# The last stage of a token tower on one core: two norms, a filter and eight experts, reworked by halves of the tokens

**Profiler page.** How to read it: one execution, slowest core, us unless ns; L and a number is a source line. 1 busy time by engine, 2 the same in 40 slices (tenths; PEclk the granted TensorE clock), 3 DMA queues, 4 the chain that set the end, 5 groups by cost and what they waited for, 6 DMA issues and landing times.

```text
span 570.3 us, 8384 instructions
## 1 busy us (share of the span) xinstructions
PE 545.0 (96%) x2076; PEld 315.6 (55%) x2076; DVE 437.7 (77%) x1532; ACT 378.8 (66%) x867; POOL 446.4 (78%) x349
## 2 busy tenths in 40 slices
PE   4899799999999999999999999999999999899995
PEld 3557455655565555556565655565665555645431
DVE  3359699889989998998999899889878676464412
ACT  3433587868787788788686877887886877420322
POOL 5810899999999999999999999999999997200000
PEclk9975799999999999999999999999999999899878
DMA  7003898999999988888999889989889870200000
GB/s 236 1 2 115 302 311 282 303 306 304 277 278 279 316 280 283 305 288 284 275 308 280 272 296 312 274 278 301 285 294 281 275 228 2 92 2 0 0 1 14
DMA packets 49441, 125.79 MB, mean 221 GB/s; under 512 B 5696, under 2 KB 6416, under 8 KB 49264
## 3 DMA queue, kind: packets, MB, share of 16 engines
q1 hardware_dynamic: 49104, 124.96, 68.5%
q10 hardware_dynamic: 288, 0.30, 0.2%
HBM read 123.43 MB, written 1.80 MB: 220 GB/s over the span
## 4 chain that ended last, share of the span: by engine, by line
PE 79%; DVE 13%; ACT 4%; issue 2%; POOL 1%; DMA 1%; DVEq 0%; SPq 0%; ACTq 0%; POOLq 0%
PE ps L1395 53%; DVE rings L1048 4%; PE ps L1519 3%; PE ps L1236 2%; PE ps L1306 2%; PE ps L1427 1%; PE ps L1424 1%; PE ps L1554 1%; PE ps L1571 1%; PE ps L1435 1%; ACT ps L747 1%; PE ps L1411 1%; PE ps L1456 1%; PE ps L1343 1%; DVE zbc L348 1%
## 5 line engine op out<-in xcount | busy, mean ns | idle before, releaser
L540 POOL TENSOR_TENSOR rings<-sp_sb,s0t 128x770 f32<-128x770 f32 x256 | 420.2, 1705 | 21.4 <-ACT s0t L668 20.9
L1395 PE MATMUL ps<-rings,tab_sb 128*128 128x384 f32 (+1 forms) x1024 | 360.9, 498 | 3.7 <-issue 3.2
L747 ACT ACTIVATE ps<-rings,eps_sb 128x384 f32<-128x384 f32 (+1 forms) x512 | 278.6, 576 | 85.3 <-DVE rings L1048 75.1
L1048 DVE SCALAR_TENSOR_TENSOR rings<-rings,ps 128x384 f32<-128x384 f32 (+1 forms) x512 | 260.4, 550 | 50.6 <-ACT ps L747 43.0
L1395 PEld LDWEIGHTS ps<-rings,tab_sb 128*128 128x128 f32 x1024 | 183.7, 190 | 138.6 <-DVE rings L1048 34.5
L1236 PE MATMUL ps<-const_sb 128*128 128x384 f32 x60 | 27.0, 593 | 0.0
L788 ACT ACTIVATE sp_sb<-ps,bn 128x772 f32<-128x772 f32 x8 | 8.0, 994 | 17.8 <-PE ps L1554 11.9
L1188 DVE TENSOR_TENSOR sp_sb<-sp_sb 128x772 f32<-128x772 f32 x4 | 3.8, 962 | 20.2 <-ACT sp_sb L788 15.2
L940 DVE MATCH_REPLACE8 zbc<-zbc,kv 128x64 f32<-128x64 f32 x96 | 19.1, 207 | 0.0
L1236 PEld LDWEIGHTS ps<-const_sb 128*128 128x128 f32 x60 | 12.7, 226 | 10.0 <-issue 5.7
L1306 PE MATMUL ps<-m_sb,x 64*128 64x256 f32 x48 | 18.1, 526 | 0.0
(11 more groups left out here) (278 smaller groups left out, 548.1 us busy)
## 6 DMA issues: line engine op xcount, KB each, us to landing
sp_sb<-s1d SPq DMA_DIRECT2D x256, 385.0 KB, 4.6
tab_sb<-in_table SPq DMA_DIRECT2D x64, 256.0 KB, 4.8
zbc<-zd SPq DMA_DIRECT2D x8, 384.5 KB, 6.0
s1d<-s0t SPq DMA_DIRECT2D x4, 385.0 KB, 5.5
s0t<-in_moe_w SPq DMA_DIRECT2D x1, 1280.0 KB, 5.5
zbc<-in_pkw SPq DMA_DIRECT2D x1, 256.0 KB, 4.5
wqo_sb<-in_wqo SPq DMA_DIRECT2D x1, 256.0 KB, 4.7
const_sb<-in_const ACTq DMA_DIRECT2D x1, 224.5 KB, 4.4
```

The lines of the kernel that those rows point to most:

```text
L540: tt(d_sb[:, c % ND], sp_sb[:, c % NS], s0r[:, h % 2], ALU.add).then_inc(s.dp_ready, 1)
L747: nc.scalar.activation(ps[:, a, 0:hi - lo], d_sb[:, c % ND, lo:hi], ACT.Exp, bias=eps_sb[:, 2:3]).then_inc(s.e_ready, 1)
L1048: nc.vector.scalar_tensor_tensor(w_sb[:, c % NW, lo:hi], d_sb[:, c % ND, lo:hi], 0.0, ps[:, a, 0:hi - lo], ALU.is_ge, ALU.mult).then_inc(s ...
L1395: last = mm(ps[:, 4 + a, 0:hi - lo], tab_sb[:, c // GRP, c % GRP], w_sb[:, c % NW, lo:hi], start=(c == 0), stop=(c == 2 * CH - 1))
```

**Starting point.**

- time before, median of 3 runs: 571.89 us (571.22 to 574.11)
- the profiled execution: 572.15 us, span 570.3 us
- mean granted TensorE clock: 0.96 of full
- busy share of the span: PE 96%, POOL 78%, DVE 77%, ACT 66%
- end of the loop: VectorE reads the last gathered sums at: 484.42 us

**Task.**

```python
h = tokens(x)                                             # 4 batches x 193 tokens x 64 features
h = h + ssm(_layernorm(h))
h = h + pk_attention(_layernorm(h))                       # 8 heads, keys and values gathered by product keys
h = h + _L1_attn_ref(_layernorm(h), W1, W2, bias, memory_weights)
h = h + _L1_ffn_ref(_layernorm(h), Wr, br, W1, b1, g1, ..., Wo, bo)

def _layernorm(x, axis=-1, eps=1e-05):
    m = jnp.mean(x, axis=axis, keepdims=True)
    v = jnp.var(x, axis=axis, keepdims=True)
    return (x - m) / jnp.sqrt(v + eps)

def _L1_attn_ref(input_data, W1, W2, bias, memory_weights):   # a filter of 40 taps over time
    m = memory_weights.shape[0] - 1
    total = jnp.sum(input_data, axis=1, keepdims=True)
    for l in range(1, m + 1):
        shifted = jnp.pad(input_data[:, :T - l], ((0, 0), (l, 0), (0, 0)))
        h_hatt = h_hatt + memory_weights[l] * shifted
        win = win + shifted
    h_hatt = h_hatt + memory_weights[0] * (total - win)
    return input_data @ W1 + h_hatt @ W2 + bias

def _L1_ffn_ref(x, ...):                                  # 8 experts, 64 wide
    w = jax.nn.softmax(jnp.mean(x, axis=0) @ Wr + br, axis=-1)
    h = jax.nn.relu(_bn(jnp.einsum('bfd,edh->bfeh', x, W1) + b1, g1, be1, m1, v1))
    h = jax.nn.relu(_bn(jnp.einsum('bfeh,ehk->bfek', h, W2) + b2, g2, be2, m2, v2))
    y = jnp.einsum('bfeh,ehd->bfed', h, Wo) + bo
    return jnp.einsum('bfed,fe->bfd', y, w)
```

**Patch.** The residual is turned to tokens on partitions in head 0 and is the starting value of the attention's sum, where zeros were before. The first norm is taken there, with bn_stats for each token and reciprocals of 128 x 4, half by half; the normed tokens are then transposed into the filter's input, and the residual is transposed as well. The second norm keeps features on partitions, but its variance goes to a tile of 97 x 4, so that the reciprocal is taken there and is spread again by matmuls. Expert work is cut into 8 units (pair and half) which rotate over two banks for each layer; the gate is read from PSUM. The filter's weights are built before the loop, and the expert weights are loaded in five pieces during head 3. The matmuls of `keep_busy` in the tail go from 23 to 3. In the excerpt, most removed lines are left out, since they stand in the code above.

```diff
@@ -66,7 +66,14 @@
 TOK_X, TOK_Z, TOK_H, TOK_U = range(4)
 PK_ORDER = 1, 2, 3, 0
 TAIL_BANK = 6, 0
-MEAN_K, VAR_K = 5, 9
+TAIL_VW = 2, 3
+TURN_K, MEAN_K, VAR_K, SPREAD_K = 2, 4, 7, 9
+RQ_AT, RQ_OUT = 9, 11
+QT = 97
+QTILES = 0, 97, 193, 289
+GTILES = 0, T - QT
@@ -411,6 +361,11 @@
                 sp.wait_ge(s.w_used, NW + (h - 1) * 2 * CH + (g + 1) * GRP)
                 sp.dma_start(tab_sb[:, g].rearrange("p c k -> p (c k)"),
                              table[h * NTG + g].rearrange("(j i) c k -> i j (c k)", j=2)).then_inc(tab_in[g], 16)
+            def expert_weights(i):
+                if i == 0:
+                    sp.wait_ge(s.s1_stored, 16 * (H // 2))
+                sp.dma_start(moew[:, i], moe_w[:, i]).then_inc(s.in_moe_w, 16)
             sp.wait_ge(s.even_ready, 1)
@@ -430,9 +385,9 @@
                         store_second(1)
                     if h == 1 and c in (0, NS):
                         store_second(2 + c // NS)
-            sp.wait_ge(s.w_used, NW + H * 2 * CH)
-            sp.dma_start(moew, moe_w).then_inc(s.in_moe_w, 16)
+                    if h == MOEW_AT and c % 6 == 3 and c // 6 < 5:
+                        expert_weights(c // 6)
             for a, (lo, hi) in enumerate(HALF_T):
                 sp.wait_ge(s.out_ready, a + 1)
                 sp.dma_start(out[:, lo:hi], rest[:, lo:hi]).then_inc(s.out_done, 16)
@@ -529,8 +484,17 @@
             nc.gpsimd.memset(simc[:], 0.0)
             nc.gpsimd.memset(s1f[:, :, FLAT:WIDE], 0.0).then_inc(s.even_ready, 1)
             pool.sem_inc(s.dp_ready, NS)
-            nc.gpsimd.memset(rq0[:], 0.0)
-            nc.gpsimd.memset(rq1[:], 0.0).then_inc(s.rq_zero, 1)
+            nc.gpsimd.memset(rqa[:], 1.0)
+            nc.gpsimd.memset(one1[:], 1.0)
+            pool.wait_ge(s.in_fir, 16)
@@ -747,10 +701,18 @@
                     nc.scalar.activation(ps[:, a, 0:hi - lo], d_sb[:, c % ND, lo:hi], ACT.Exp,
                                          bias=eps_sb[:, 2:3]).then_inc(s.e_ready, 1)
+            def residual_in():
+                act.wait_ge(s.rq_first, 1)
+                nc.scalar.copy(rq0[:], ps[:, 7, 0:NB * D].rearrange("p (b e) -> p b e", b=NB))
+                nc.scalar.copy(rq1[:], ps[0:T - TILE, 7, NB * D:2 * NB * D].rearrange("p (b e) -> p b e", b=NB)).then_inc(s.rq_in, 1)
...
+            def residual_out(a):
+                act.wait_ge(s.tot_done, a + 1)
+                nc.scalar.activation(tot[:, 1, 2 * a:2 * a + 2], ps[0:D, 7, 2 * a:2 * a + 2], ACT.Copy, scale=col("m0")).then_inc(s.fir_tot, 1)
+                act.wait_ge(s.fir_tb, a + 1)
+                nc.scalar.activation(tot[:, 2, 2 * a:2 * a + 2], ps[0:D, 7, NB + 2 * a:NB + 2 * a + 2], ACT.Identity,
+                                     bias=col("l1_bias")).then_inc(s.fir_tbs, 1)
+                act.wait_ge(s.fir_tbs, a + 1)
+                for b in range(2):
+                    at = 2 * a + b
+                    last = nc.scalar.activation(rest[:, at * T:(at + 1) * T], ps[0:D, TAIL_BANK[a], b * T:(b + 1) * T], ACT.Identity,
+                                                bias=tot[:, 2, at:at + 1])
+                last.then_inc(s.res_out, 1)
+            def square_lm(a):
+                lo, hi = HALF_T[a]
+                act.wait_ge(s.lm_xc, a + 1)
+                nc.scalar.activation(lnw[:, 1, lo:hi], lnw[:, 0, lo:hi], ACT.Square).then_inc(s.lm_sq, 1)
+            def deviation_lm(a):
+                act.wait_ge(s.lm_var, a + 1)
+                nc.scalar.activation(lmd[:, a], ps[0:QT, 6 + a, 0:4], ACT.Sqrt, bias=eps_sb[0:QT, 0:1]).then_inc(s.lm_std, 1)
+            def rectify(u, l):
+                done, hid, p = (s.moe_h1, s.moe_h2)[l], (h1[:, u % 4], h2[:, u])[l], u % EP
+                act.wait_ge(done, u + 1)
+                if l == 0 and u >= 4:
+                    act.wait_ge(s.moe_h2, u - 3)
+                nc.scalar.activation(hid.rearrange("p b t -> p (b t)"), ps[:, 2 * l + u % 2, 0:2 * T], ACT.Relu,
+                                     bias=bn[:, 1, p, l:l + 1], scale=bn[:, 0, p, l:l + 1]).then_inc((s.moe_a1, s.moe_a2)[l], 1)
+            for a in range(2):
+                values_out(H - 1, a, TAIL_VW[a])
+            prob_exps(H - 1, 0)
+            prob_exps(H - 1, 1)
+            probs_out(H - 1, 0, TAIL_BANK[0])
             preload_sqrt(5)
...
+            probs_out(H - 1, 1, TAIL_BANK[1])
+            deviation_rq(0)
+            turned_in(0)
+            residual_out(0)
+            deviation_rq(1)
+            turned_in(1)
+            residual_out(1)
+            square_lm(0)
+            deviation_lm(0)
             act.wait_ge(s.bn_ready, 1)
             rectify(0, 0)
+            rectify(1, 0)
+            square_lm(1)
+            rectify(2, 0)
+            deviation_lm(1)
+            rectify(3, 0)
+            preload_exp(6)
+            for u in range(3):
+                rectify(u, 1)
             act.wait_ge(s.moe_nm, 1)
+            nc.scalar.activation(lg[:, 1], lg[:, 0], ACT.Exp, scale=1.0 / NB).then_inc(s.moe_le, 1)
+            rectify(3, 1)
+            rectify(4, 0)
+            rectify(5, 0)
+            act.wait_ge(s.moe_gt, 1)
+            nc.scalar.copy(gt[:], ps[0:E_, 7, 0:T]).then_inc(s.moe_gts, 1)
+            rectify(6, 0)
+            rectify(7, 0)
+            for u in range(EP, 2 * EP):
+                rectify(u, 1)
         @block.vector
         def _(dve_):
@@ -1133,62 +1126,97 @@
                             normed_kv(h - 1)
                         attend(h - 1, c)
                     prepare(h, c)
+            n1 = T - TILE
+            def stats_rq(a):
+                for b in (2 * a, 2 * a + 1):
+                    nc.vector.bn_stats(rqs[:, b, 0], rq0[:, b])
+                    last = nc.vector.bn_stats(rqs[0:n1, b, 1], rq1[:, b])
+                link(last)
+                for b in (2 * a, 2 * a + 1):
+                    nc.vector.bn_aggr(rqa[:, b, 0], rqs[:, b, 0])
+                    last = nc.vector.bn_aggr(rqa[0:n1, b, 1], rqs[0:n1, b, 1])
+                last.then_inc(s.lt_stat, 1)
+            def norm_rq(a):
+                dve.wait_ge(s.lt_std, a + 1)
+                link(nc.vector.reciprocal(rqr[:, 2 * a:2 * a + 2], rqd[:, 2 * a:2 * a + 2]))
+                for b in (2 * a, 2 * a + 1):
+                    nc.vector.tensor_scalar(a0[:, b, 0:D], rq0[:, b], rqa[:, b, 0, 0:1], rqr[:, b, 0:1], ALU.subtract, ALU.mult)
+                    last = nc.vector.tensor_scalar(a1[:, b, 0:D], rq1[:, b], rqa[0:n1, b, 1, 0:1], rqr[0:n1, b, 1:2],
+                                                   ALU.subtract, ALU.mult)
+                last.then_inc(s.lt_nrm, 1)
...
+            def residual_fir(a):
+                lo, hi = HALF_T[a]
+                dve.wait_ge(s.fir_done, a + 1)
+                dve.wait_ge(s.res_out, a + 1)
+                link(nc.vector.tensor_tensor(rest[:, lo:hi], rest[:, lo:hi], ps[0:D, 2 + a, 0:2 * T], ALU.add))
+                r = shaped(rest[:])[:, 2 * a:2 * a + 2, FAR:T]
+                nc.vector.tensor_tensor(r, r, ps[D:128, 2 + a, 0:2 * T].rearrange("p (b t) -> p b t", b=2)[:, :, 0:T - FAR], ALU.add
+                                        ).then_inc(s.res_fir, 1)
+            def centre_lm(a):
+                lo, hi = HALF_T[a]
+                dve.wait_ge(s.lm_mean, a + 1)
+                nc.vector.tensor_tensor(lnw[:, 0, lo:hi], rest[:, lo:hi], ps[0:D, 4 + a, 0:2 * T], ALU.subtract).then_inc(s.lm_xc, 1)
+            def scale_lm(a):
+                lo, hi = HALF_T[a]
+                dve.wait_ge(s.lm_std, a + 1)
+                nc.vector.reciprocal(lmr[:, a], lmd[:, a]).then_inc(s.lm_rinv, 1)
+                dve.wait_ge(s.lm_spread, a + 1)
+                nc.vector.tensor_tensor(xl[:, lo:hi], lnw[:, 0, lo:hi], ps[0:D, 4 + a, 0:2 * T], ALU.mult).then_inc(s.lm_out, 1)
             normed_kv(H - 1)
             for a in range(2):
+                mask_scores(H - 1, a, TAIL_BANK[a])
+            prob_sums(H - 1, 0)
+            to_residual(H - 1, 0, TAIL_BANK[0])
+            dve.wait_ge(s.res_att, 2 * H)
+            stats_rq(0)
+            norm_rq(0)
+            shifted_in(0)
+            prob_sums(H - 1, 1)
+            to_residual(H - 1, 1, TAIL_BANK[1])
+            dve.wait_ge(s.res_att, 2 * H + 1)
+            stats_rq(1)
+            norm_rq(1)
+            shifted_in(1)
+            residual_fir(0)
+            dve.wait_ge(s.res_fir, 1)
+            centre_lm(0)
+            scale_lm(0)
+            residual_fir(1)
+            dve.wait_ge(s.res_fir, 2)
+            centre_lm(1)
+            scale_lm(1)
             dve.wait_ge(s.moe_log, 1)
+            logits = ps[0:QT, 6, 0:2 * E_].rearrange("p (f e) -> p f e", f=2)
+            link(nc.vector.tensor_reduce(lsum[:, 0], logits, AX, ALU.max))
+            nc.vector.tensor_tensor(lg[:, 0], logits, lsum[:, 0].unsqueeze(2).broadcast_to([QT, 2, E_]), ALU.subtract).then_inc(s.moe_nm, 1)
             dve.wait_ge(s.moe_le, 1)
+            link(nc.vector.reduce_sum(lsum[:, 1], lg[:, 1], AX))
```

(245 more changed lines are left out.)

146 lines of the change are left out of this document (25 added, 121 removed).

**After the run.** Run time went down by 2.9%.

The kernel after takes 558.15 us (median of 4 runs, 553.95 to 562.48), beside 573.0 us for the kernel before on the same chip: a ratio of 0.9706 with a 95% interval of 0.9668 to 0.9744, in which the slowest run, 562.48 us, is left out as disturbed. The forecast was 555 us, in a range of 547 to 564.

A forecast was written before the change was run, and what follows sets the result against it. The loop was taken as bound by GpSimd's additions, the tail by latency. Tail terms of 6, 8 and 6 us make 20; 571.9 - 20 + 4 gives about 556 us; predicted 555, range 547 to 564.

The forecast's parts named there:

- That the loop would not change: Loop before the tail: bound by GpSimd's additions, left alone; filter weights fit its 20.9 us wait, expert weights' load costs nothing.
- From the loop's end to the filter: First part of the tail, 22.2 us before: hidden fillers and dropped steps, less small VectorE steps, give 16 us, 6 less.
- 4 us aside for the clock: Whole tail: 4 us taken back from the 20 us gain, since with less filler the TensorE clock can fall again.
- From the filter's start to the first expert layer: 28.2 us before: first half normed inside the filter, units start right behind it; about 20 us, 8 less.
- The expert part: 35.5 us from 534.85 to the span's end: units of half the columns overlap long chains; 29 us, 6 less.
- the price of the fillers: Tail: 3.8 us of filler before the filter to be hidden, 4.5 us behind it; 4 us returned for the clock.
- the strongest way to the other side: Whole tail at low clock: some 96 passes cost 0.3 us more each, 29 us, giving 581 us; chance of slower 0.03.
- The tail's net gain: Tail of 86 us behind 484.42: 20 us less from three parts, 4 us taken back for the clock.

**Why the prediction was right, and where its terms were off.**

The main cause of the gain is a shorter tail (85.9 to 68.6 us in the profiled executions), by two parts that need each other: the norms no longer make the tail wait for large reciprocals (64 x 386 elements, 2.57 us each), and expert units of half the columns start while the second half is still normed. The tails of the profiled executions, from VectorE's last read of the loop to the end, with the mean clock, and the median time of each kernel with its ratio to the kernel before on the same chip (which took 573.0 to 574.1 us):

| tail | us | clock | time, us | ratio |
|---|---|---|---|---|
| kernel before | 85.9 | 0.89 | 573.0 | 1 |
| before without its fillers | 92.8 | 0.71 | 579.3 | 1.010 |
| new norms, old experts | 85.3 | 0.78 | 573.3 | 1.000 |
| new norms, old experts, seven fillers more | 78.6 | 0.89 | 568.5 | 0.992 |
| old norms, new expert units | 86.7 | 0.76 | 572.4 | 0.998 |
| old norms, new expert units, six fillers more | 80.4 | 0.87 | 566.9 | 0.990 |
| kernel after | 68.6 | 0.89 | 558.2 | 0.971 |
| after, six fillers more in the last head | 71.2 | 0.88 | 559.3 | 0.976 |
| after, residual copied later in head 0 | 71.1 | 0.88 | 558.4 | 0.974 |

At a mean clock of 0.88 to 0.89, everything but the units takes 7.3 us from the tail (85.9 to 78.6) and the units 7.4 to 10.0 us more (78.6 to 71.2, 71.1 and 68.6). Each part alone came to nothing, 573.3 and 572.4 us: each left TensorE waiting behind the filter, and the clock was then at half its rate for 27 and 33 us. With fillers in those waits the parts gained 0.8 and 1.0% apart, beside 2.9% together, so some 1.1% comes only with both. These fillers held the clock for a part of the way alone.

"Everything but the units" also holds the weights, which are built and loaded earlier; no run has them alone. In the profile of the kernel before, GpSimd had built the filter's weights by 488.5 us and the expert weights had landed by 490 us, over 16 us ahead of the filter's start at 506.6, so they did not hold the tail up there.

Point by point:

- That the loop would not change held for GpSimd's additions (420.2 us, then 420.5). I gave it no cost; in the profiled execution it ended 3.7 us later. Two runs with the same loop, or nearly so, ended it at 484.60 and 484.93 us, beside 484.42 before, so a fixed cost of that size is not shown.
- From the loop's end to the filter I expected 6 us less and set 4 us aside for the clock in the whole tail. The stage lost 4.2 us (22.2 to 18.0) at a clock of 0.71. With fillers that held the clock there it took 14.2 us, so at the full clock the term was too small by 2 us, and the clock took 3.8 us of it back, nearly all that was set aside.
- From the filter's start to the first expert layer I expected 8 us less; it lost 8.4 us (28.2 to 19.9), both at a clock of 1.00. This is the surest term: the first half is normed inside the filter, and nothing stands between the filter and the first unit.
- The expert part was to lose 6 us by overlap and lost 4.7 (35.5 to 30.8); TensorE's waits between matmuls fell from 3.8 to 0.6 us, though the second half's norm now lies in this stage. But the clock there rose from 0.78 to 0.93 as well. In two other profiled executions with the same expert code, at 0.85 and 0.77, the stage took 34.2 and 37.1 us. So overlap takes the waits away, as expected, but the size of this term was luck: it depends on where the low clock falls.
- The step that failed is the price of the fillers. I counted filler matmuls on the chain as time that the new order hides, and the clock's return as 4 us. Taken out alone, they made the kernel before 5.7 us slower, with the tail's mean clock at 0.71 instead of 0.89. There they paid for themselves. In the kernel after useful work stands in most of their places, and six fillers more left the time unchanged (559.3 us beside 558.2).
- That the clock might stay low through the tail, at 581 us, was the strongest way to the other side. It did not happen in the kernel after, but it is a real one: with the units alone the clock was low for 32.7 us, and the time was 572.4 us.

The end came 3 us above the point forecast. The tail's net gain was 17.3 us in the profiled execution, and 14.7 and 14.8 us in two others with the same or nearly the same tail, where 16 were expected: the sum is right, while its terms erred to both sides. The 3.7 us ahead of the tail account for the difference in the first of these executions. How much of them comes with the change stays open: the loop ended between 483.3 and 485.7 us in four executions with the old norms and between 484.6 and 489.4 in five with the new.

**What to carry to other kernels.**

Before filler matmuls are counted as removable, take them out alone and look at the granted clock behind them: here 23 of them were worth 5.7 us. In a tail of short dependent steps, judge a change by what TensorE does in the gap that it leaves; two changes that gain nothing apart can gain 2.9% together: here each closed the wait behind which the other lost the clock. Small reciprocals (97 x 4 in place of 64 x 386) and units that start on the half that is ready did that here.

**What the runs showed of the hardware.**

A full engine did not bring the clock back at once: with the units alone TensorE was busy for 32.13 of 32.70 us at a granted clock of 0.50, which is the 1.2 GHz level. The Trainium skill's page "TensorE: Matmul & The Clock Gate", section "What's actually happening", says that the low level is the default and that activity releases it. The fall here, behind a wait of 2.4 us, fits that; for the 32.7 us it would have given a return to the full level, and the measurement decides.

Nor does a gap by itself tell when the clock falls, or for how long. In the kernel after, TensorE stood 0.58 us among the experts, waiting for ScalarE, which spent 1.28 us on loading the table of the exponential (the line L532). It kept its clock for over 8 us more, without another wait, and was then at half its clock from about 542.2 to 545.6 us. The table load and three windows:

```profile
531.21 1.28 ACT L532
...
530.00:535.00 5.00, 4.42 (x26) 2.58 (x25) 0.73 (x2) 4.09 (x7) 0.00 (x0) 1.00 0.00 0
535.00:540.00 5.00, 5.00 (x25) 2.90 (x24) 0.86 (x5) 2.55 (x7) 0.00 (x0) 1.00 0.01 3
540.00:545.00 5.00, 5.00 (x15) 2.84 (x14) 2.51 (x5) 2.21 (x4) 0.00 (x0) 0.72 0.00 0
```

With the six extra fillers in the last head, the same gap came at the same place of the program, and the clock fell some 2.4 us behind it, until about 545.6 us:

```profile
525.00:530.00 5.00, 4.42 (x25) 3.09 (x24) 0.65 (x3) 2.36 (x6) 0.00 (x0) 0.86 0.00 0
530.00:535.00 5.00, 5.00 (x9) 1.75 (x8) 0.51 (x3) 2.29 (x5) 0.00 (x0) 0.50 0.00 0
```

With the residual copied later it fell 4.7 us behind the gap, from 534.0 to 544.2 us. The same expert code thus had a low stretch of 3.4, 17.1 and 10.2 us. No run here shows what decided between them.
